# Gamma and beta as transposed rows, prologue work spread over three engines, u projected in halves between score tiles

## What was changed

Gamma and beta were loaded element by element into columns on ScalarE's DMA queue, and VectorE made the copy with swapped halves. Now six row loads on SyncE's queue fill an 8-row tile (plain and with swapped halves), TensorE transposes it, and VectorE copies 8 columns. The high part of the weights is cast by ScalarE instead of VectorE; two of the four scalings of x go from ScalarE to VectorE; one of the sine products goes to ScalarE. The transposes and the copy of the output weights move behind the bias window. Sine is loaded first, then W2's first part, then cosine, each with a semaphore of its own. In the pipeline the halves of u are projected before the third and before the fourth score tile. Small moves: two steps of the block table behind `ln2_apply`, the last count behind the first two score tiles, two late adds by two blocks.

```diff
-ADD_LATE_AT = 69
+ADD_LATE_AT = 71
...
-                sp.dma_start(b1_rows[:, :], b1.rearrange("e (c p) -> (e c) p", p=P)).then_inc(s_ld_b1, 16)
+                sp.dma_start(b1_rows[0:NE * T, :], b1.rearrange("e (c p) -> (e c) p", p=P)).then_inc(s_ld_b1, 16)
                 sp.dma_start(g_col[:, :], g.partition_broadcast(P)).then_inc(s_ld_g, 16)
+                for k, w in enumerate((gamma, beta)):
+                    sp.dma_start(gb_rows[2 * k:2 * k + 2, :], w).then_inc(s_ld_gb, 16)
+                    for lo, hi in ((0, HALF), (HALF, 0)):
+                        sp.dma_start(gb_rows[4 + 2 * k:6 + 2 * k, lo:lo + HALF], w[:, hi:hi + HALF]).then_inc(s_ld_gb, 16)
...
-                for table, ins in ((cosT, rope_cos), (sinT, rope_sin)):
-                    sp.dma_start(table, ins).then_inc(s_ld_rope, 16)
+                sp.dma_start(sinT, rope_sin).then_inc(s_ld_sin, 16)
                 load_W2(0, 1, s_ld_w2_first)
+                sp.dma_start(cosT, rope_cos).then_inc(s_ld_cos, 16)
...
-                for k, w in enumerate((gamma, beta)):
-                    act.dma_start(gb[:, k, :], w.rearrange("k s -> s k")).then_inc(s_ld_small, 16)
...
+            def weights_high():
+                act.wait_ge(s_wT_ps, 1)
+                nc.scalar.activation(uvT[:, 0, :], B_uv[:, 0:640], ACT.Copy).then_inc(s_wT, 1)
...
-            scaled_x(0)
+            weights_high()
+            scaled_x(0, T // 2)
             evac_xT(0, 0)
+            act.wait_ge(s_ld_sin, 16)
+            act.wait_ge(beta_step, 1)
+            nc.scalar.activation(rope_beta[:, 1, :], sinT, ACT.Copy, scale=gb_far[:, 1, 1:2]).then_inc(beta_step, 1)
...
+            te.wait_ge(s_ld_gb, 16 * 6)
+            nc.tensor.transpose(B_o[:, 768:776], gb_rows[:, :], ident[0:8, 0:8]).then_inc(s_gb_ps, 1)
             fill(FILL)
             transpose_x(0)
...
             bias_window()
+            weights_out()
...
             for n, p, a, r, q in pipeline(te):
+                if a == BATCH - 1:
+                    count(1, OLD)
+                scores(a, (0, 1))
                 if a == BATCH - 2:
                     count(0, FIRST)
-                if a == BATCH - 1:
-                    count(1, OLD)
-                scores(a)
                 if p is not None:
-                    project_u(p, q + 1)
+                    project_u(p, q + 1, (0,))
+                scores(a, (2,))
+                if p is not None:
+                    project_u(p, q + 1, (1,))
+                scores(a, (3,))
                 attend(a, q, (0,))
...
-            def weights_high():
-                dve.wait_ge(s_wT_ps, 1)
-                cp(uvT[:, 0, :], B_uv[:, 0:640]).then_inc(s_wT, 1)
...
+            def first_rows():
+
+                dve.wait_ge(rg_ready, 2)
+                apart(dve)
+                for t in range(T // 2, T):
+                    ts(xs[:, t, :], x_all[:, t, :], rg[:, t:t + 1], mrg[:, t:t + 1], ALU.mult, ALU.add).then_inc(xs_rest, 1)
...
             first_apply()
-            weights_high()
+            first_rows()
             weights_low()
-            first_mean()
-            far_affine()
+            both_affines()
             beta_sin()
             xT_rest(0, 0)
             beta_cos()
+            first_mean()
             first_rope()
             bias_window()
+            weights_out()
...
-                if a == BATCH - 2:
-                    next(first_table)
-                    next(first_table)
                 if a == BATCH - 1:
                     next(rest)
                     next(first_table)
                 ln2_apply(r, q + 1)
+                if a == BATCH - 2:
+                    next(first_table)
+                    next(first_table)
```

More of the change, by code:

```diff
@@ L107, in build_layer @@
         ident_r = sb("ident_r", [P, P], f32r)
-        gb = sb("gb", [P, 2, 2])
         g_col = sb("g_col", [P, 1])
-        gb_far = sb("gb_far", [P, 2, 2])
+        gb_both = sb("gb_both", [P, 2, 2, 2])
+        gb, gb_far = gb_both[:, 0], gb_both[:, 1]
         rope_tab = sb("rope_tab", [P, 2, L])
@@ L122, in build_layer @@
         b1_rows = sb("b1_rows", [NE * T, P])
+        gb_rows = sb("gb_rows", [8, P])
         b1_min = sb("b1_min", [P, NE * T])
@@ L236, in build_layer @@
         s_dve0, s_act0 = sem("setup_dve_step"), sem("table_loaded")
-        s_ld_uvw, s_ld_b1, s_ld_small, s_ld_skew = sem("uvw_loaded"), sem("b1_loaded"), sem("small_loaded"), sem("skew_loaded")
-        s_w_row, s_ld_rope, s_ld_rep, s_ld_w1 = sem("bias_row_filled"), sem("rope_loaded"), sem("rep_loaded"), sem("w1_loaded")
+        s_ld_ow, s_ld_gb, s_gb_ps = sem("ow_loaded"), sem("gamma_beta_loaded"), sem("gamma_beta_ps")
+        s_ld_uvw, s_ld_b1, xs_rest, s_ld_skew = sem("uvw_loaded"), sem("b1_loaded"), sem("first_rows_scaled"), sem("skew_loaded")
+        s_ld_sin, s_ld_cos = sem("sin_loaded"), sem("cos_loaded")
+        s_w_row, s_ld_rep, s_ld_w1 = sem("bias_row_filled"), sem("rep_loaded"), sem("w1_loaded")
         s_ld_w2_first, s_ld_w2_next, s_ld_w2 = sem("w2_first_loaded"), sem("w2_next_loaded"), sem("w2_loaded")
@@ L485, in first_pow, with first_pow_mean @@
                 pool.tensor_tensor(rs1[:, 0, 1, :], pw1[:, 1, :], minus_half[:, 0:T], ALU.pow).then_inc(ln1_rstd, 1)
+            def first_pow_mean():
                 pool.wait_ge(first_var, 1)
@@ L538, in _ @@
             bias_columns()
+            first_pow_mean()
             ln1_pow(1, 1)
@@ L584, in _ @@
             act.dma_start(w_row[:, 0:NREL], w_rel).then_inc(s_ld_skew, 16)
-            act.dma_start(ow_raw[:, :], o_w).then_inc(s_ld_uvw, 16)
+            act.dma_start(ow_raw[:, :], o_w).then_inc(s_ld_ow, 16)
             act.wait_ge(s_pool0, 1)
@@ L631, in exps, with tile_affine, scaled_x @@
                 nc.scalar.activation(th[:, :, :], lm[:, :, :], ACT.Tanh, scale=0.5).then_inc(exp_done, 1)
-            def tile_affine(outs, ins, scale, bias, each=None):
-                for t in range(T):
+            def weights_high():
+                act.wait_ge(s_wT_ps, 1)
+                nc.scalar.activation(uvT[:, 0, :], B_uv[:, 0:640], ACT.Copy).then_inc(s_wT, 1)
+            def tile_affine(outs, ins, scale, bias, each=None, tiles=T):
+                for t in range(tiles):
                     last = nc.scalar.activation(outs(t), ins(t), ACT.Identity, bias=bias[:, t:t + 1],
                                                 scale=scale[:, t:t + 1])
-                    if each is not None and t < T - 1:
+                    if each is not None and t < tiles - 1:
                         last.then_inc(each, 1)
                 return last
-            def scaled_x(b):
+            def scaled_x(b, tiles=T):
                 act.wait_ge(rg_ready, 2 * b + 2)
@@ L646, in scaled_x @@
                 tile_affine(lambda t: xs[:, t, :], lambda t: x_all[:, bass.ds(b * T + t, 1), :].rearrange("p a d -> p (a d)"),
-                            rg, mrg, xs_ready).then_inc(xs_ready, 1)
+                            rg, mrg, xs_ready, tiles).then_inc(xs_ready, T + 1 - tiles)
             def first_norm(b, q):
@@ L768, in _ @@
             nc.tensor.transpose(B_m[:, 0:NE * T], b1_rows[:, :], ident[0:NE * T, 0:NE * T]).then_inc(s_b1_ps, 1)
-            te.wait_ge(s_ld_uvw, 32)
-            for c in range(4):
+            te.wait_ge(s_ld_uvw, 16)
+            for c in range(5):
                 last = nc.tensor.transpose(B_uv[:, c * P:(c + 1) * P], uvw_raw[:, c, :], ident[:, :])
-            nc.tensor.transpose(B_uv[:, 4 * P:5 * P], uvw_raw[:, 4, :], ident[:, :])
-            for c in range(2):
-                last = nc.tensor.transpose(B_uv[:, 640 + c * P:768 + c * P], ow_raw[:, c * P:(c + 1) * P], ident[:, :])
             last.then_inc(s_wT_ps, 1)
@@ L789, in bias_window, with weights_out @@
                                             start=True, stop=True)
+                last.then_inc(s_wT_ps, 1)
+            def weights_out():
+                te.wait_ge(s_ld_ow, 16)
+                te.wait_ge(beta_step, 1)
+                for c in range(2):
+                    last = nc.tensor.transpose(B_o[:, 512 + c * P:640 + c * P], ow_raw[:, c * P:(c + 1) * P], ident[:, :])
                 last.then_inc(s_wT_ps, 1)
@@ L813, in transpose_x @@
                 for t in range(T):
-                    te.wait_ge(xs_ready, T * b + t + 1)
+                    if b == 0 and t >= T // 2:
+                        te.wait_ge(xs_rest, t - T // 2 + 1)
+                    else:
+                        te.wait_ge(xs_ready, T * b + t + 1)
                     last = nc.tensor.transpose(B_xT[:, t * P:(t + 1) * P], xs[:, t, :], ident[:, :])
@@ L825, in project_base, with project_u @@
                 last.then_inc(proj_ps, 1)
-            def project_u(b, q):
+            def project_u(b, q, halves=range(2)):
                 after(te, silu_done, 3 * b)
-                for c in range(2):
+                for c in halves:
                     for k, (w_part, x_part) in enumerate(PARTS):
@@ L832, in project_u @@
```

(34 more changed lines are left out.)

## What the kernel has to compute

```python
xn = layernorm(x); xn = xn / max(norm(xn) * D**-0.5, EPS) * g
uv = silu(xn @ uv_w.T)                       # u: 256, v: 256, base: 128
base = rope(base[:, :, None, :] * gamma + beta); q, k = base[:, :, 0], base[:, :, 1]
kernel = square(relu((q @ k.T + w_rel[idx]) / sqrt(128)))
x = x + ln_x * res_scale + (u * (kernel @ v)) @ o_w.T     # ln_x = layernorm(x)
# then: top-2 of 8 experts per row, relu(xn @ W1 + b1) @ W2 + b2, weighted, + x
```

## Baseline

| what | before |
|---|---|
| time, median of 3 runs | 317.21 us (315.2 to 317.24) |
| profiled execution: time, span | 316.66 us, 314.9 us |
| TensorE (PE) busy | 304.9 us, 97% |
| VectorE (DVE) busy | 241.2 us, 77% |
| ScalarE (ACT) busy | 216.7 us, 69% |
| granted TensorE clock | 1.0 in all of the span |
| first base projection (L823) starts | 11.61 us |
| first score matmul (L849) starts | 17.46 us |
| gamma, beta loads, issue to landing | 4.4 and 6.1 us |
| g load, issue to landing | 4.7 us |
| first part of W2, issue to landing | 6.2 us |

### Its profile

How to read it: one execution, slowest core, us unless ns; L and a number is a source line. 1 busy time by engine, 2 the same in 40 slices (tenths; PEclk the granted TensorE clock), 3 DMA queues, 4 the chain that set the end, 5 groups by cost and what they waited for, 6 DMA issues and landing times.

```text
span 314.9 us, 7669 instructions
## 1 busy us (share of the span) xinstructions
PE 304.9 (97%) x2017; PEld 245.3 (78%) x2017; DVE 241.2 (77%) x806; ACT 216.7 (69%) x439; POOL 187.9 (60%) x188
## 2 busy tenths in 40 slices
PE   7899999999999999999999999999999999999996
PEld 7656565757566675755648999989999999999995
DVE  4977569899989999898998778995455555588775
ACT  2688587585757758571552777769888887798661
POOL 5146143188787878858472778777776445555440
PEclk9999999999999999999999999999999999999999
DMA  6995261011010111102043314333443222683844
GB/s 161 259 259 175 72 176 33 0 53 43 32 53 29 60 42 47 49 9 84 17 120 70 90 51 126 89 92 107 105 109 93 78 79 68 168 260 86 255 132 133
DMA packets 40956, 31.20 MB, mean 99 GB/s; under 512 B 5659, under 2 KB 36944, under 8 KB 40916
## 3 DMA queue, kind: packets, MB, share of 16 engines
q1 hardware_dynamic: 35456, 21.88, 25.3%
q0 software_dynamic: 4192, 8.44, 8.0%
q10 hardware_dynamic: 1268, 0.40, 0.6%
HBM read 16.95 MB, written 11.88 MB: 92 GB/s over the span
## 4 chain that ended last, share of the span: by engine, by line
PE 73%; DVE 9%; DMA 7%; issue 5%; ACT 4%; SPq 1%; POOL 1%; DVEq 0%; ACTq 0%; POOLq 0%
PE B_o L867 17%; PE B_o L933 15%; PE B_uv L922 14%; PE B_S L849 5%; PE B_o L876 4%; PE B_uv L839 3%; PE B_uv L831 3%; ACT s_rel L662 3%; DMA y<-u,xb 3%; PE B_m L892 2%; PE B_xT L823 2%; PE B_m L804 2%; DVE K L1391 2%; DMA g_col<-L_attn_g 1%; DMA x_all<-y 1%
## 5 line engine op out<-in xcount | busy, mean ns | idle before, releaser
L568 POOL DMA_INDIRECT y<-u,xb x67 | 67.7, 1011 | 41.8 <-ACT u L695 30.0
L528 POOL DMA_INDIRECT slots<-rows,pos x64 | 68.3, 1067 | 18.1 <-issue 17.8
L933 PE MATMUL B_o<-W2s,K 128*128 x568 | 75.9, 277 | 1.7 <-DVE acc L1192 0.8
L933 PEld LDWEIGHTS B_o<-W2s,K 128*128 128x128 f32 x568 | 69.0, 192 | 3.3 <-issue 3.0
L867 PE MATMUL B_o<-K,v 128*128 128x512 f32 x128 | 60.4, 598 | 0.0
L922 PE MATMUL B_uv<-xbT,t 128*128 128x128 f32 x288 | 38.0, 275 | 0.0
L867 PEld LDWEIGHTS B_o<-K,v 128*128 128x128 f32 x128 | 22.6, 190 | 18.0 <-issue 17.4
L684 ACT ACTIVATE t<-W1s 128x644 f32 x36 | 26.5, 738 | 14.4 <-DVE yd L1397 13.3
L849 PE MATMUL B_S<-qk 128*128 128x512 f32 x64 | 34.2, 616 | 1.3 <-DVE qk L1158 0.3
L922 PEld LDWEIGHTS B_uv<-xbT,t 128*128 128x128 f32 x288 | 35.0, 192 | 0.5 <-issue 0.5
L1391 DVE TENSOR_TENSOR K<-B_uv,t 128x512 f32<-128x512 f32 x36 | 24.7, 687 | 13.0 <-PE B_uv L922 13.0
(11 more groups left out here) (239 smaller groups left out, 634.7 us busy)
## 6 DMA issues: line engine op xcount, KB each, us to landing
xb<-slots SPq DMA_DIRECT2D x71, 65.0 KB, 2.0
x_all<-L_attn_x SPq DMA_DIRECT2D x8, 256.0 KB, 3.0
W1s<-L_ffn_W SPq DMA_DIRECT2D x1, 2048.0 KB, 10.3
rows<-rows SPq DMA_DIRECT2D x8, 256.0 KB, 2.6
x_all<-y SPq DMA_DIRECT2D x4, 512.0 KB, 4.6
out<-acc SPq DMA_DIRECT2D x7, 256.0 KB, 5.0
y<-u,xb POOLq DMA_INDIRECT x67, 2.4
slots<-rows,pos POOLq DMA_INDIRECT x64, 2.4
```

The lines of the kernel that those rows point to most:

```text
L528: pool.indirect_dma_start(out=slots, out_offset=bass.IndirectOffsetOnAxis(ap=pos[:, q % 2, c:c + 1], axis=0), in_=rows[:, q % 2, c // T, c ...
L568: pool.indirect_dma_start(out=y2, out_offset=bass.IndirectOffsetOnAxis(ap=xb[:, k, D:D + 1].bitcast(u32), axis=0), in_=yb[:, k, :], in_off ...
L933: last = nc.tensor.matmul(B_y[n % 2], hT[:, n % 2, c * P:(c + 1) * P], W2s[:, bass.ds(w + c * D, D)], start=(c == 0), stop=(c == T - 1))
```

## Timing with the edit

About level: a run takes 0.47% more time than it did.

The change made the kernel slower. Its median is 317.97 us (37 runs, 316.24 to 320.05) against 316.16 us for the kernel before in the same jobs (37 runs); the ratio is 1.0047, 95% interval 1.0031 to 1.0063, so about 1.5 us.

A forecast was written before the change was run, and what follows sets the result against it. The prediction took TensorE, busy for 97% of the span, to set the time. From 317.2 us it took 2.1 us for the scores and 0.6 us for the prologue, giving 314.5 us, range 312.8 to 316.3.

The forecast's parts named there:

- laying the halves of u into a wait between score tiles: Scores of the pipelined rounds: u before the third and fourth tile covers a wait, 0.35 us a batch, about 2.1 us over six.
- a shorter prologue: Before the first base projection: cast, copy and two scalings leave their chains, over 1.2 us; after later loads 0.6 us remain.
- the rest: At the end, two adds move behind the last blocks and delay one output store: nothing to win, perhaps 0.2 us to lose.
- a way to 317.8 us: Strongest counter-case: small loads land at 9 to 10 us, first transposes 1.5 us later, VectorE work piles up, scores gain little.

## Review

### Why the prediction was wrong

The prediction said 314.5 us, 2.7 us less than before: 2.1 us from laying the halves of u into a wait between score tiles, 0.6 us from a shorter prologue, nothing from the rest. The kernel became 0.47% slower, about 1.5 us. A round, below, is the pipeline's work from the residual sum of one batch to that of the next.

**The main cause: the moved table steps, which the prediction left out.** With two steps of VectorE's block table moved behind `ln2_apply` in one round, and nothing else, the kernel before took 1.0048 of its time (1.0023 to 1.0072). With those steps alone put back, the changed kernel took 0.9975 (0.9956 to 0.9995) and was faster than before. The steps take 1.75 us, from 136.90 to 138.65 us, and used to fill a time in which VectorE waits for the power that GpSimd computes for the layernorm. Behind `ln2_apply` they stand on VectorE's chain to the gate (the product with u), on which TensorE's output matmuls wait. The round grew from 17.81 to 18.67 us, and it would have shrunk to 17.03 us with u in halves: within the change the move costs 1.64 us. By the timed runs it is 0.72% (1.0047 against 0.9975), about 2.3 us. The prediction's sum has no term for it, and gives no reason for leaving it out.

**The prologue: wrong in sign.** The prediction took work off VectorE's chain, set the later loads against it and left a gain of 0.6 us. The prologue's changes alone took 1.0037 (1.0008 to 1.0066) of the time, about 1.2 us more. VectorE's work did come off: what the base projection needs from it was ready at 10.93 us instead of 11.46. But the projection then waited for W2's first part and started at 11.68 us instead of 11.61. W2 lands at 10.7 to 11.3 us in three traces with this prologue, against 10.1 us before, and its matmuls stand ahead of the projection in TensorE's order. The prediction knew that this load takes 6.2 us from issue to landing and that it would be issued later (2 to 3 us was its figure; it became 1.31 us), but its sum holds no wait for it.

The prediction did name a way to 317.8 us, close to the 317.97 measured, and that is luck: it wanted gamma and beta to land at 9 to 10 us, the first transposes to start 1.5 us later and little gain in the scores. In the trace TensorE turns gamma and beta at 6.96 us, the first transposes of x start at 8.20 us (8.23 before), and the scores gain.

The six small loads are what push. Added to the kernel before, read by nothing, they made it 1.0070 (1.0046 to 1.0093) of its time: in the trace TensorE waited 2.90 us for W2. The whole prologue pays less than that, probably since it also moves work off VectorE and drops the element-wise loads. A second, smaller price is the output weights' copy at its new place: it adds 0.3 us between the first scores and the first residual sum in each of the four traces that have it there. No single edit that was tried mends the prologue. With W2's first part issued ahead of the small loads it still took 1.0032, though in that trace the first residual sum came 0.1 us earlier than in the kernel before; with the output weights' copy and the gamma and beta transpose moved out of the way too, 1.0015 (0.9993 to 1.0036), and there the waits showed up at sine (0.57 us) and at W2's last part (0.69 us). Why the kernel with the early W2 is still 1.0 us slower, and how the 1.2 us split between the loads, stays open: the intervals are as wide as the pieces.

**u in halves: right on the tiles, wrong on the rounds.** The stretch of the scores shortened by 0.38 us, as forecast (0.35). But six rounds times 0.35 us took TensorE for the engine that sets every round. Alone, with the count moved as in the change, the edit gave 1.3 us (0.9959, 0.9943 to 0.9975), and by the trace 1.33 us, of which 0.54 us in the first two rounds and 0.78 us in the sixth. Some 0.4 us of the latter go with the count, which no longer holds up that round's scores. Rounds 3 to 5 stayed at 18.44 us. There VectorE and GpSimd wait for each other in turn: VectorE's residual sum releases GpSimd's round of powers, scatters and multiplications, behind its middle an 8-column cast on VectorE lasts 1.6 to 2.0 us, until GpSimd's 1.28 us multiplication is over, and the next residual sum follows from there. With that multiplication cut to one element a row the cast took 0.26 us and the rounds 18.01 us, and VectorE then waited for TensorE. The Trainium skill, "SBUF — State Buffer", section "SBUF: two separate sides", says that a port pair shared by VectorE and GpSimd is an exclusive lock: whichever starts first of a GpSimd instruction and a VectorE instruction in a 2-port mode (or with two inputs in SBUF, against a GpSimd instruction that reads SBUF) has it for its whole length, and the other blocks. The trace agrees in that the cast ends with the multiplication (91.78 and 91.74 us). But its record begins 0.67 us ahead of the multiplication's, and no run shows which of them took the ports first or whether this cast runs in such a mode. Another small instruction looks the same: the scaling by `rs` of 128x4 elements in round 6 of the kernel before, at 138.86 us, lasts 1.19 us, to the end of GpSimd's 1.28 us addition that began at 138.74 us; the median of its eight instances is 0.17 us.

That loop could have been read before: the kernel before had residual sums 18.44 us apart, and the cast already lasted 1.58 to 1.59 us in rounds 3 to 5. But TensorE counted as busy for 18.27 of 18.40 us there (97.60 to 116.00 us), though the round could shrink to 18.01 us: short waits between matmuls count as busy. The chain of waits doesn't show them either; in the changed kernel it holds nothing but TensorE and 0.04 us of issue from 79.09 to 97.55 us.

**The sum.** Table +0.48%, prologue +0.37%, u in halves -0.41%: together +0.44%, against +0.47% measured. That it fits so well is partly luck, since table and halves meet in round 6 and each interval is 0.15% to 0.3% to either side; the changed kernel with the prologue of before wasn't tried. The two traces add up in their own way: up to the last residual sum (170.86 against 170.03 us) the prologue costs 0.40 us, rounds 1 and 2 give back 0.47, rounds 3 to 5 nothing, round 6 costs 0.86 and round 7 0.03. The two late adds weren't tried alone. In the trace the store of batch 6 is issued at 310.16 us instead of 309.22; the last stores, at 312.67 instead of 312.21, are later by as much as the span is longer (0.5 us), so they show no loss.

**The clock.** TensorE's granted clock is 1.0 all through the profiled executions of before and after. In the changed kernel with the table steps put back, TensorE waited 1.86 us for W2 and the clock then fell. The stretches of that trace (stretch, its length, then busy us of PE, PEld, DVE, ACT and POOL, the granted clock, the DMA share, GB/s):

```profile
8.00:11.30 3.30, 1.38 (x10) 1.14 (x11) 2.21 (x5) 1.60 (x4) 0.86 (x1) 0.97 0.92 256
11.30:15.00 3.70, 3.69 (x13) 2.43 (x14) 1.49 (x3) 0.26 (x1) 0.00 (x0) 0.56 0.61 172
```

W2's matmuls start 0.59 us later there than in the changed kernel's trace (11.30 against 10.71 us), and the first scores 2.06 us later (19.62 against 17.56). Mean clocks of 0.989 to 0.995 show in six executions of the changed kernel (317.97 to 319.24 us) and in none of the 79 executions of the kernel before that were timed beside the experiments (0.999 or 1.000); where the new prologue was tried alone they show in three of twelve, so they come with it. They aren't the main loss: without these six the changed kernel's median is 317.59 us, still 1.4 us above the kernel before, and its slowest executions (319.72, 319.96 and 320.05 us) had a mean clock of 1.000. What made those slow isn't shown.

### What to carry to other kernels

Before small steps are moved on a busy engine, look at what ends the wait that they stand in: work that fills a wait is free, and behind the wait it can cost almost its whole length (here 0.86 us of 1.75 alone, and 1.64 us where TensorE had become faster in that round). A saving on the engine that is busy 97% counts only in rounds whose spacing that engine sets; compare the spacing of one repeated instruction with the sum of the engine's bare work, and look for a small instruction that lasts far longer than its like. Small loads put ahead of big ones in a queue cost their issue time to every later load, and the price is paid wherever one of those is awaited.

### What the runs showed that was not expected

- A cast of 128x8 on VectorE, 0.17 us where GpSimd doesn't multiply, lasted 1.99 us beside a multiplication on GpSimd, and a round of 18.44 us became 18.01 us with that multiplication cut to one element a row.
- Six loads of at most 1 KB, read by nothing, cost 2.2 us: about 1.2 us in the executions whose clock stayed at 1.00, 1.9 to 3.8 us in the others.
- After waits of 1.86 and 2.90 us on TensorE in the prologue the granted clock was 0.56 and 0.64 over the next 3.70 and 4.72 us, mixed of its two levels (1.2 and 2.4 GHz). After waits of 1.14 us (the changed kernel) and 1.44 us (its prologue alone) it stayed at 1.00.
